# Second layer of a two-layer attention kernel: cross-attention's first products one at a time at four places of a self-attention step, and the first loads waited for on two semaphores

### What does this kernel compute?

```python
h = _ln(x, ln1_g, ln1_b)
q, k, v = h @ sa_wq + sa_bq, h @ sa_wk + sa_bk, h @ sa_wv + sa_bv      # q scaled by HD ** -0.5
x = x + (attn(rope(q), rope(k), v, causal=True) @ sa_wo + sa_bo)
h = _ln(x, ln2_g, ln2_b)
q, k, v = h @ ca_wq + ca_bq, y @ ca_wk + ca_bk, y @ ca_wv + ca_bv
x = x + (attn(rope(q), rope(k), v, causal=False) @ ca_wo + ca_bo)
h = _ln(x, ln3_g, ln3_b)
return x + (gelu(h @ fc1_w + fc1_b) @ fc2_w + fc2_b)
```

### What was edited?

The 64 products were placed in pairs, two pairs a step (steps 13 to 26) and one pair a step (27 to 30). Now they stand singly at three or four places of steps 12 to 30: behind the first values, behind the first scores, behind the transposition of the next task's sources, and (every third step) behind the second values. The turns of the keys and queries that they need are moved to match. Of the eleven first loads five (weights, gain, offset) now signal a semaphore of their own; the first two norms wait for no load, the first transposed copies and products wait for these five, and the biases and the rotation for the other six. The first norms come ahead of the statistics of the other entries, and the addition of the output bias is split off from the norm (`output_bias`).

```diff
@@ -782,17 +782,18 @@
     SINGLE_AT = {kt: 2 * KT + i for i, kt in enumerate((0, 4, 6, 8, 11, 12))}
     COPY_LATER = 1
     RUN_X, RUN_Y = 8, 9
-    RUN_TURN = {8: ("K", 0, 0), 9: ("K", 0, 1), 10: ("K", 0, 2), 11: ("K", 0, 3), 12: ("Q", 0),
+    RUN_TURN = {7: ("K", 0, 0), 8: ("K", 0, 1), 9: ("K", 0, 2), 10: ("K", 0, 3), 11: ("Q", 0),
                 13: ("K", 1, 0), 14: ("K", 1, 1), 15: ("K", 1, 2), 16: ("K", 1, 3), 17: ("Q", 1),
-                20: ("K", 2, 0), 21: ("K", 2, 1), 22: ("K", 2, 2), 23: ("K", 2, 3), 24: ("Q", 2)}
+                22: ("K", 2, 0), 23: ("K", 2, 1), 24: ("K", 2, 2), 25: ("K", 2, 3), 26: ("Q", 2)}
     RUN_M = {}
-    for s in range(13, 31):
-        for place in range(2 if s < 27 else 1):
-            RUN_M[s, place] = 2 * len(RUN_M)
+    for s in range(12, 31):
+        for place in range(4 if s % 3 == 0 else 3):
+            RUN_M[s, place] = len(RUN_M)
 
     def run_products(s, place):
+
         n = RUN_M.get((s, place))
-        return [] if n is None else [(n // 32, n % 32), (n // 32, n % 32 + 1)]
+        return [] if n is None else [(n // 32, n % 32)]
 
     def ends_batch(T):
         return T >= 0 and T % G1 == G1 - 1
@@ -813,13 +814,14 @@
     for s in range(-3, SA):
         if 0 <= s + 2 < SA:
             RING += [("m", s + 2, 0), ("m", s + 2, 1)]
-        RING += [("M", c, m) for c, m in run_products(s, 0)]
+        RING += [("M", c, m) for place in range(2) for c, m in run_products(s, place)]
         if 0 <= s + 2 < SA:
             RING += [("m", s + 2, 2), ("m", s + 2, 3)]
         if s >= 1:
             RING.append(("O", s - 1))
         if s + 3 < SA:
             RING.append(("k", s + 3))
+        RING += [("M", c, m) for c, m in run_products(s, 2)]
         if ends_batch(s - 1):
             RING.append(("A", s - 1))
         if ends_batch(s - 2):
@@ -832,7 +834,7 @@
             RING.append(("y", 0))
         if s in RUN_TURN:
             RING.append(RUN_TURN[s])
-        RING += [("M", c, m) for c, m in run_products(s, 1)]
+        RING += [("M", c, m) for c, m in run_products(s, 3)]
         if 0 <= s + 2 <= SA:
             RING.append(("S", s + 2))
     for c in range(SA):
@@ -913,7 +915,7 @@
         ring = [ctx.enter_context(nc.psum_tensor(f"la_ring{i}", [P, 512], F32)) for i in range(NRING)]
         pO = ctx.enter_context(nc.psum_tensor("la_pO", [P, 512], F32))
 
-        s_in, c_in, kv_free = sem("s_in"), sem("c_in"), sem("kv_free")
+        w_in, s_in, c_in, kv_free = sem("w_in"), sem("s_in"), sem("c_in"), sem("kv_free")
         kv_in = [sem(f"kv_in{i}") for i in range(2)]
         st1, ag1, sd1, rs1, xn1, biased1 = sem("st1"), sem("ag1"), sem("sd1"), sem("rs1"), sem("xn1"), sem("biased1")
         st2, ag2, sd2, rs2, xn2, biased2 = sem("st2"), sem("ag2"), sem("sd2"), sem("rs2"), sem("xn2"), sem("biased2")
@@ -922,7 +924,7 @@
         k_hi, keys_ready, q_hi, q_split, v_ready = sem("k_hi"), sem("keys_ready"), sem("q_hi"), sem("q_split"), sem("v_ready")
         r_mm, r_act, r_dve, m_neg = sem("r_mm"), sem("r_act"), sem("r_dve"), sem("m_neg")
         st_mm, ex, pv, o_ev, rd = sem("st_mm"), sem("ex"), sem("pv"), sem("o_ev"), sem("rd")
-        S_LOADS, C_LOADS = 16 * 11, 16 * 7
+        W_LOADS, S_LOADS, C_LOADS = 16 * 5, 16 * 6, 16 * 7
         block = ctx.enter_context(nc.Block())
 
         def product(m):
@@ -944,9 +946,9 @@
                 sp.dma_start(to, row.rearrange("(p o) -> p o", o=1)).then_inc(done, 16)
 
             for i in range(3):
-                sp.dma_start(wqkv[:, i * D:(i + 1) * D], sa["w"][i]).then_inc(s_in, 16)
-            column(gcol[:, 0:1], sa["g"], s_in)
-            column(bcol[:, 0:1], sa["beta"], s_in)
+                sp.dma_start(wqkv[:, i * D:(i + 1) * D], sa["w"][i]).then_inc(w_in, 16)
+            column(gcol[:, 0:1], sa["g"], w_in)
+            column(bcol[:, 0:1], sa["beta"], w_in)
             for i in range(3):
                 sp.dma_start(bqkv[:, i * D:(i + 1) * D], row_everywhere(sa["b"][i])).then_inc(s_in, 16)
             sp.dma_start(tabs[:].rearrange("p a t d -> p (a t d)"), consts["rope"]).then_inc(s_in, 16)
@@ -1128,7 +1130,7 @@
 
             def self_products(b, qt):
                 if b == 0:
-                    pe.wait_ge(s_in, S_LOADS)
+                    pe.wait_ge(w_in, W_LOADS)
                 pe.wait_ge(r_act, ACT_DONE["X", b])
                 to = take(("Y", b, qt))
                 nc.tensor.matmul(to[:, 0:QKV], hTs[:, qt * P:(qt + 1) * P], wqkv[:], start=True, stop=True).then_inc(r_mm, 1)
@@ -1297,11 +1299,13 @@
                     self_maxima(s + 2, 1)
                 if s >= 0:
                     self_values(s, 0)
+                for c, m in run_products(s, 0):
+                    maxima_products(c, [m])
                 if 0 <= s + 1 < SA:
                     self_scores(s + 1, 0)
                 elif s + 1 == SA:
                     cross_scores(SA, 0)
-                for c, m in run_products(s, 0):
+                for c, m in run_products(s, 1):
                     maxima_products(c, [m])
                 if 0 <= s + 2 < SA:
                     self_maxima(s + 2, 0)
@@ -1309,6 +1313,8 @@
                     turn_values(s - 1)
                 if s + 3 < SA:
                     turn_self(s + 3)
+                for c, m in run_products(s, 2):
+                    maxima_products(c, [m])
                 if ends_batch(s - 1):
                     turn_attention(s - 1)
                 if ends_batch(s - 2):
@@ -1327,10 +1333,10 @@
                         turn_keys(*RUN_TURN[s][1:])
                     else:
                         turn_queries(*RUN_TURN[s][1:])
-                for c, m in run_products(s, 1):
-                    maxima_products(c, [m])
                 if s >= 0:
                     self_values(s, 1)
+                for c, m in run_products(s, 3):
+                    maxima_products(c, [m])
                 if 0 <= s + 1 < SA:
                     self_scores(s + 1, 1)
                 elif s + 1 == SA:
@@ -1428,9 +1434,10 @@
             deviation(0, 0, 1, ag1, 1, sd1)
             deviation(0, 1, B, ag1, 2, sd1)
             act.preload_act_table(ACT.Exp)
-            act.wait_ge(s_in, S_LOADS)
+            act.wait_ge(w_in, W_LOADS)
             for b in range(2):
                 normed_copy("X", hTs, 0, b)
+            act.wait_ge(s_in, S_LOADS)
 
             for s in range(-3, SA):
                 if s >= 1:
@@ -1505,7 +1512,7 @@
                 dve.wait_ge(sd, count)
                 nc.vector.reciprocal(rstd[:, layer, QT * lo:QT * hi], std[:, layer, QT * lo:QT * hi]).then_inc(rs, 1)
 
-            def normed(layer, b, to, use, rs, count, xn, biased):
+            def normed(layer, b, to, use, rs, count, xn):
                 dve.wait_ge(rs, count)
                 if b:
                     dve.wait_ge(r_mm, filled((use, b - 1)))
@@ -1514,6 +1521,8 @@
                     last = nc.vector.tensor_scalar(to[:, qt, :], xs[:, t * D:(t + 1) * D], mv[:, layer, t, 0:1],
                                                    rstd[:, layer, t:t + 1], ALU.subtract, ALU.mult)
                 last.then_inc(xn, 1)
+
+            def output_bias(layer, b, xn, biased):
                 dve.wait_ge(xn, b + 1)
                 x = xs[:, QT * b * D:QT * (b + 1) * D].rearrange("p (t d) -> p t d", d=D)
                 nc.vector.tensor_tensor(x, x, bo_sb[:, layer, :].unsqueeze(1).broadcast_to([P, QT, D]), ALU.add).then_inc(biased, 1)
@@ -1576,29 +1585,34 @@
 
             nc.vector.memset(eps_c[:], eps)
             statistics(0, [0], st1, ag1)
+            inverse(0, 0, 1, sd1, 1, rs1)
+            normed(0, 0, xhs, "X", rs1, 1, xn1)
             statistics(0, range(1, B), st1, ag1)
-            inverse(0, 0, 1, sd1, 1, rs1)
+            inverse(0, 1, B, sd1, 2, rs1)
+            normed(0, 1, xhs, "X", rs1, 2, xn1)
             dve.wait_ge(s_in, S_LOADS)
-            normed(0, 0, xhs, "X", rs1, 1, xn1, biased1)
-            inverse(0, 1, B, sd1, 2, rs1)
-            for qt in range(QT):
-                self_biases(0, qt)
-            normed(0, 1, xhs, "X", rs1, 2, xn1, biased1)
-            for qt in range(QT):
-                self_biases(1, qt)
+            for b in range(2):
+                for qt in range(QT):
+                    self_biases(b, qt)
+            for b in range(2):
+                output_bias(0, b, xn1, biased1)
 
             for s in range(-3, SA):
                 b = next_batch(s)
                 if 0 <= s + 2 < SA:
                     self_maxima(s + 2, (0, 1))
-                for c, m in run_products(s, 0):
-                    maxima(c, [m])
+                for place in range(2):
+                    for c, m in run_products(s, place):
+                        maxima(c, [m])
                 if 0 <= s + 2 < SA:
                     self_maxima(s + 2, (2, 3))
                 if s >= 1:
                     normalize(s - 1)
+                for c, m in run_products(s, 2):
+                    maxima(c, [m])
```

(11 more changed lines are left out.)

### What does the profiler show before the change?

How to read it: one execution, slowest core, us unless ns; L and a number is a source line. 1 busy time by engine, 2 the same in 40 slices (tenths; PEclk the granted TensorE clock), 3 DMA queues, 4 the chain that set the end, 5 groups by cost and what they waited for, 6 DMA issues and landing times. The chain is left out here.

```text
span 2498.8 us, 41922 instructions
## 1 busy us (share of the span) xinstructions
PE 2351.9 (94%) x15776; PEld 1447.0 (58%) x15776; DVE 1936.3 (77%) x3175; ACT 1758.0 (70%) x2680; POOL 1221.2 (49%) x602
## 2 busy tenths in 40 slices
PE   5999999999999999999999957888999999999997
PEld 4666766766666666667667634444444444444444
DVE  3888888888888888888888854565678778777862
ACT  3777777777777777777777734655777777777774
POOL 0569678688687696596696774321210211112000
PEclk7999999999999999999999977999999999999998
DMA  3000000000000000000000001000100000000001
GB/s 87 14 1 28 14 1 28 14 1 28 14 11 18 14 28 1 14 28 1 1 28 1 1 35 42 1 1 1 56 29 1 28 28 17 13 29 1 1 1 27
DMA packets 25366, 43.24 MB, mean 17 GB/s; under 512 B 3016, under 2 KB 21968, under 8 KB 23120
## 3 DMA queue, kind: packets, MB, share of 16 engines
q1 hardware_dynamic: 25168, 40.56, 4.7%
HBM read 25.87 MB, written 14.68 MB: 16 GB/s over the span
## 5 line engine op out<-in xcount | busy, mean ns | idle before, releaser
L1548 DVE TENSOR_REDUCE la_mxc<-la_ring 128x1 f32<-128x402 f32 x1024 | 533.5, 570 | 149.2 <-PE la_ring L1207 136.8
L577 ACT ACTIVATE SP<-SP 128x1024 f32<-128x1024 f32 (+1 forms) x448 | 440.4, 1004 | 231.1 <-DVE SP L688 230.4
L1392 ACT ACTIVATE la_pT<-la_st 128x1024 f32<-128x1024 f32 (+1 forms) x448 | 454.0, 1025 | 141.7 <-PE la_st L1237 111.2
L570 ACT COPY SP<-S 128x512 f32<-128x512 f32 (+1 forms) x832 | 467.5, 593 | 99.1 <-PE S L378 62.4
L676 DVE TENSOR_TENSOR mxk<-S,mxk 128x512 f32<-128x512 f32 (+1 forms) x704 | 484.6, 688 | 60.0 <-ACT SP L570 13.7
L688 DVE TENSOR_TENSOR SP<-SP,pM 128x1024 f32<-128x1024 f32 (+1 forms) x448 | 499.7, 1135 | 0.7 <-PE pM L440 0.7
L314 POOL TENSOR_TENSOR acc<-SP 128x2048 f32<-128x2048 f32 x64 | 294.3, 4599 | 336.6 <-ACT SP L577 335.9
L423 PE MATMUL pO<-SP,V 128*64 128x256 f32 (+1 forms) x3328 | 417.0, 388 | 8.3 <-DVE OA L696 8.2
L376 PE MATMUL S<-qh,cTh 128*128 128x512 f32 (+1 forms) x832 | 346.8, 417 | 2.3 <-DVE ql L662 1.4
L318 POOL TENSOR_TENSOR acc<-SP,acc 128x2048 f32<-128x2048 f32 x64 | 293.0, 4578 | 83.0 <-ACT SP L577 81.8
L378 PE MATMUL S<-qh,cTl 128*128 128x512 f32 (+1 forms) x832 | 328.2, 394 | 0.0
(11 more groups left out here) (207 smaller groups left out, 3183.5 us busy)
## 6 DMA issues: line engine op xcount, KB each, us to landing
kv_scratch<-kv SPq DMA_DIRECT2D x8, 1664.0 KB, 5.4
la_kvb<-kv_scratch SPq DMA_DIRECT2D x8, 1664.0 KB, 6.9
ctx_tok<-in_ctx SPq DMA_DIRECT2D x8, 768.0 KB
out<-xs SPq DMA_DIRECT2D x4, 256.0 KB, 2.3
SP<-in_L_xattn_wq SPq DMA_DIRECT2D x1, 512.0 KB, 3.8
SP<-in_L_xattn_wk SPq DMA_DIRECT2D x1, 512.0 KB, 4.8
V<-in_L_xattn_wv SPq DMA_DIRECT2D x1, 512.0 KB, 5.2
wo_sb<-in_L_xattn_wo SPq DMA_DIRECT2D x1, 512.0 KB, 5.3
```

Of the source, the lines that this page charges most:

```text
L570: nc.scalar.copy(SP[0:w, n % NB, tile_slot(t), :], ring[(KT * n + t) % RING][0:w, :]).then_inc(s_ev, 1)
L577: nc.scalar.activation(tiles, tiles, ACT.Exp).then_inc(ex, 1)
L1392: nc.scalar.activation(pT[0:w, i % 3, :], st[i % 2][0:w, :], ACT.Exp).then_inc(ex, 1)
L1548: nc.vector.reduce_max(mxc[:, c % 2, qt, j, k:k + 1], bank(("M", c, m))[:, 0:CH], AX.X).then_inc(r_dve, 1)
```

### How fast was the old version?

| | |
|---|---|
| time, median of 3 runs | 2499.79 us (2498.83 to 2505.43) |
| profiled execution | 2500.61 us, span 2498.8 us |
| busy: PE, DVE, ACT, POOL | 2351.9, 1936.3, 1758.0, 1221.2 us |
| self-attention loop of the second layer, about | 1515 to 1756 us of the span |

### What was expected?

Bounds: the second layer's opening chain from loads through VectorE to GpSimd, then TensorE waiting on a three-buffer ring. Sum: -4.5 - 9 - 3 - 2 + 3 = -15.5 us, giving 2484 us, range 2474 to 2494.

### What happened to the run time?

Faster: a run takes 0.69% less time than it did.

The changed kernel takes 2483.21 us (median of 5 runs, 2478.95 to 2487.06) against 2499.79 us: ratio 0.9931, 95% interval 0.9918 to 0.9944. The profiled execution has a span of 2482.8 us, 16.0 us less than before.

What follows compares the result with a forecast made beforehand.

Steps and rivals of the forecast that it cites:

- The wait of the maxima products for the pair's reductions: Self-attention steps, TensorE: with values and scores between single products, 9 of 13.0 us of waiting for reductions goes.
- The clock: TensorE, partly at 1.2 GHz in a late stretch: fewer idles may return 2 us of the 4 lost there.
- The head: Second layer's start: with fewer loads to wait for, GpSimd and all behind it come about 4.5 us sooner.
- The wait for the shifted queries: Self-attention steps, TensorE: a product ahead of the first scores fills part of the 11.1 us wait; 3 us goes.
- New waits on the ring: Self-attention steps, three-buffer ring: the new placement causes fresh waits, for which 3 us of the gain is given back.

### Why was the prediction right in its total and wrong in several terms?

The forecast was 2484 us and the time 2483.21 us; that they agree to 1 us is luck, as the sum at the end shows. The main cause of the gain is one pair of products. In the kernel before, TensorE made two cross-attention products directly ahead of a group of self-attention maxima matmuls; this group fills two buffers of the three-buffer ring, and the second was the first product's, so that it could start only when VectorE had read that product. With only one product of that pair moved ahead of the scores, and nothing else changed, the kernel took 2485.52 us instead of 2499.47 (ratio 0.9939, 0.9921 to 0.9958), nearly all of the change's 0.9931. With the pair put back into the changed kernel it took 2519.27 us, 20 us more than the kernel before with its pairs; this excess goes with a lower clock (below), whose cause is open, so the main cause rests on the single moved product.

**The wait of the maxima products for the pair's reductions (9 of 13.0 us taken off): right mechanism, too small.** The wait went from 13.0 us in 18 cases to 1.2 us in 2. One step of the kernel before (start, duration, engine, line; the idle before in brackets):

```profile
1715.27 0.45 PE L1207 MATMUL la_ring<-la_KX,la_QM 64*128 64x402 f32 x2
...
1715.76 1.06 DVE L1548 TENSOR_REDUCE la_mxc<-la_ring 128x1 f32<-128x402 f32 x2 [0.52 <-PE la_ring L1207]
...
1716.48 0.44 PE L1162 MATMUL la_ring<-la_KXs,la_QMs 64*128 64x128 f32 x4 [0.76 <-DVE la_mxc L1548]
```

With its scores and both products done, TensorE idles 0.76 us until VectorE has read the first product. One step of the changed kernel:

```profile
1688.23 1.29 DVE L1550 TENSOR_REDUCE la_src<-la_ring 128x2 f32<-128x512 f32 x2 [1.33 <-PE la_ring L1167]
...
1688.80 0.45 PE L1209 MATMUL la_ring<-la_KX,la_QM 64*128 64x402 f32 x1
1688.81 0.67 PE L1225 MATMUL la_st<-la_QSs,la_KXs 64*128 64x512 f32 x2
1689.41 0.39 PE L1231 MATMUL la_st<-maskk,identb 128*128 128x256 bf16 x2
1689.44 0.57 DVE L1557 TENSOR_REDUCE la_mxc<-la_ring 128x1 f32<-128x402 f32 x1
1689.73 0.45 PE L1209 MATMUL la_ring<-la_KX,la_QM 64*128 64x402 f32 x1
...
1690.12 0.33 PEld L1164 LDWEIGHTS la_ring<-la_KXs,la_QMs 64*128 64x128 f32 x4 [0.21 <-DVE la_mxc L1557]
1690.15 0.44 PE L1164 MATMUL la_ring<-la_KXs,la_QMs 64*128 64x128 f32 x4
```

The first product (L1209) goes at 1688.80, and its reduction (L1557) ends at 1689.44 + 0.57 = 1690.01, while TensorE does the scores (L1225) and the second product. The self maxima (L1164) need the first product's buffer at 1690.15 and find it just free: their weight load still waits 0.21 us for the reduction, the matmuls no longer do.

**The clock (2 us): right in sign, too small in the one comparison that parts it.** In steps 13 to 29 of the self loop TensorE was granted 0.95 of its clock before and 1.00 after, the missing share being time at 1.2 GHz. Steps 13 to 26 can be compared in three kernels with the same 56 products in them: the kernel before, that with only the new head (the loads and first norms at the start of the layer), and that with only the one product moved (span, then busy time of PE first; the last figure but two is the granted clock):

```profile
1612.19:1731.14 118.95, 99.63 (x744) 55.92 (x743) 73.77 (x187) 61.86 (x133) 23.97 (x41) 0.94 0.00 1
```

```profile
1610.03:1725.65 115.62, 95.28 (x745) 53.14 (x743) 73.80 (x187) 61.76 (x133) 23.93 (x41) 0.99 0.00 1
```

```profile
1613.01:1718.99 105.98, 98.94 (x744) 53.56 (x743) 74.07 (x187) 61.47 (x133) 23.94 (x41) 1.00 0.01 1
```

The first two have the same wait, 10.7 and 10.8 us, and differ by 3.3 us: that is the clock. The third has no such wait and is another 9.6 us shorter, mostly by the waits. So the idles do not cost a fixed amount of clock. With the pair put back into the changed kernel, steps 13 to 29 held 13.4 us of the wait at a granted clock of 0.84, against 13.0 us at 0.95 in the kernel before; what decides between such levels was not tried. The Trainium skill, "TensorE: Matmul & The Clock Gate", section "A second HAM failure mode: psum-queue depth-cycling", tells of a kernel whose short idles between groups of matmuls, as it cycles through PSUM banks, make the clock swing between its two levels. These traces agree in part: 0.84 and 0.95 with the idles against 1.00 without them, but 0.99 with them in one.

**The head (4.5 us): the step that failed.** The forecast was that with fewer loads to wait for at the start of the layer GpSimd starts 4.5 us sooner, and all behind it too. Waiting for fewer loads did bring GpSimd forward by 3.99 us and the first transposition of sources by 3.82. It was wrong that all behind it comes forward as well. The head alone measured 2501.17 us, ratio 0.9998 (0.9982 to 1.0014), and the products without it 2484.23 us, against 2483.21 for both together. The intervals leave room for 4 us; the traces show the lead being lost. The next stretch, from the first transposition of sources to the shifted queries of step 1, before and after the change (span, then busy time of PE first; the last figure but two is the granted clock):

```profile
1515.64:1539.28 23.64, 20.58 (x135) 12.06 (x136) 9.53 (x22) 12.10 (x28) 11.66 (x19) 0.69 0.00 1
```

```profile
1509.93:1539.28 29.35, 26.61 (x135) 14.64 (x136) 9.53 (x22) 12.81 (x29) 11.64 (x19) 0.50 0.00 1
```

The 135 matmuls are the same. TensorE, which had waited for the head, starts them sooner but stays at 1.2 GHz for all but the last of them, where before it rose to 2.4 GHz on the way. In slices of 4 us the clock leaves 0.50 in 1528 to 1532 us before (0.73) and only in 1536 to 1540 after (0.62), though after the change TensorE is busy for 4.00 us of each of the four slices from 1520 to 1536 ahead of the rise, and before the change of one, 1524 to 1528. All three traces with the new head show 0.50 in this stretch, all three with the old one 0.67 to 0.70. At its end the changed kernel is 48.86 us behind its first load and the kernel before 46.97. That the lead is lost there is shown; why the clock rises later when the work comes sooner was not tried.

**The wait for the shifted queries (the queries with their maxima, copied by ScalarE; 3 us): too large.** It was 11.1 us and is 9.3 us, for in 12 steps the product placed ahead of the scores now shows the wait instead. So 1.8 us at most, and it is a wait of the weight loads: in the list of the matmuls' own waits it is 0.4 us, in one case, before, and does not appear after. The forecast priced a wait that the matmuls hardly had.

**New waits on the ring (3 us given back): almost none came.** Two entries in the list of TensorE's waits grow, by 0.8 us each. The wait of the transpositions of the next sources for VectorE even fell, from 7.6 to 2.5 us.

**The sum.** The steps behind step 1 brought 14.8 us in the trace, where 9 + 3 + 2 - 3 = 11 was forecast; the head brought nothing instead of 4.5. Two errors of about 4 us cancelled, by luck. In the profiled executions another 3.1 us came from stretches whose instructions were not changed. The other steps of the change (one step earlier, four places, more even filling) show no gain of their own: the single moved product, with steps and places as before, reached 2485.52 us, and the intervals of all three kernels overlap.

### What carries over to other kernels?

Where a ring of buffers is shared, look at which earlier use a matmul must find emptied, and put other work of the same engine between the two; a pair back to back puts the reader's time on the path. Read the wait from the trace, from the matmuls' own list and not from that of the weight loads alone, and expect more than the wait itself where the idles also keep TensorE off its full clock; how much more differed from trace to trace here. A lead won ahead of a stretch in which TensorE runs at its slower level is worth only what is left at the end of that stretch: compare the two traces there, not at the first event that moved.

### What did the runs show of the hardware that was not expected?

In the changed kernel TensorE stayed at 1.2 GHz for the 29.35 us of a stretch in which its matmuls were busy for 26.61 us; with the same matmuls starting about 4 us later behind the first load, the kernel before was granted 0.69 in 23.64 us. The lead did not only shrink: the earlier start reached the end of the stretch 1.89 us later behind its first load.

The same wait came with very different clocks: in steps 13 to 26 of the self loop 10.8 us of it at a granted clock of 0.99 (new head alone) and 10.7 us at 0.94 (the kernel before), in steps 13 to 29 13.0 us at 0.95 (the kernel before) and 13.4 us at 0.84 (pair put back). It differs between executions of one kernel too: of the 17 of the kernel before beside the experiments, the five fastest (2495 to 2497 us) had a mean granted clock of 0.977 to 0.981 and the four slowest (2507 to 2509 us) 0.972 or 0.973.
